# Two-layer attention and expert kernel: second weight loads two turns earlier, a float16 sort, and weight splits a turn behind

**Trace summary.** One profiled execution on the slowest core, in us unless ns is written; L12 is line 12 of the kernel. 1 busy time (PEld: TensorE's weight loads), 2 busy tenths in 40 slices (PEclk: granted clock), 3 DMA queues, 4 the chain that ended last, 5 costly groups with the idle time before them and its releaser, 6 DMA issues.

```text
span 208.9 us, 3276 instructions; the slowest of 8 cores (202.9 to 208.9 us)
## 1 busy us (share of the span) xinstructions
PE 141.8 (68%) x1291; PEld 75.4 (36%) x1291; DVE 106.9 (51%) x237; ACT 90.8 (43%) x131; POOL 65.3 (31%) x63
## 2 busy tenths in 40 slices
PE   4599995999897740009900794674888977788581
PEld 1245432344443520001600163353334754555340
DVE  2789895403275660002230126965558589555843
ACT  2275943137568460000540047744211385877710
POOL 7300422000513482000740050948002130876700
PEclk9969986599999585555995599767579999999976
DMA  5999999994131319970179002003000000000001
GB/s 159 226 331 333 309 322 358 331 329 130 43 109 53 100 30 296 270 307 3 49 191 384 28 35 69 0 5 100 1 3 0 2 0 3 0 3 0 3 0 50
DMA packets 5646, 25.93 MB, mean 124 GB/s; under 512 B 640, under 2 KB 896, under 8 KB 3712
## 3 DMA queue, kind: packets, MB, share of 16 engines
q1 hardware_dynamic: 4464, 17.87, 27.3%
q0 software_dynamic: 1168, 7.86, 11.4%
HBM read 24.42 MB, written 1.31 MB: 123 GB/s over the span
## 4 chain that ended last, share of the span: by engine, by line
PE 37%; DVE 19%; DMA 16%; POOL 10%; issue 9%; ACT 7%; DVEq 0%; POOLq 0%
DMA w_exp<-in_w_exp,spare_at 12%; PE psBW L1423 7%; POOL p_lo L533 5%; PE psS L1167 4%; PE psBW L1167 4%; DVE qs L1046 3%; PE psBW L1407 3%; POOL w_exp L506 3%; DMA x<-in_x 2%; PE psT L1181 2%; ACT w_qkv L567 2%; DVE w_qkv L754 2%; PE psS L1234 2%; PE psO L1291 2%; DMA ffn<-y_rows,slot_at 2%
## 5 line engine op out<-in xcount | busy, mean ns | idle before, releaser
L533 POOL TENSOR_TENSOR p_lo<-p,p_hi 128x1536 f16<-128x1536 f32 (+2 forms) x11 | 29.1, 2644 | 83.8 <-PE psO L1295 56.3
L1046 DVE TENSOR_REDUCE qs<-psS 128x2 f16<-128x512 f32 (+1 forms) x40 | 26.2, 691 | 46.1 <-PE psS L1234 37.9
L1423 PE MATMUL psBW<-w_exp,slots 128*32 128x512 f32 x128 | 19.0, 694 | 30.8 <-DMA w_exp<-in_w_exp,spare_at 30.8
L666 ACT ACTIVATE qmT<-psT 128x512 f16<-128x512 f16 (+1 forms) x16 | 7.8, 490 | 47.8 <-PE psT L1181 47.8
L754 DVE SCALAR_TENSOR_TENSOR w_qkv<-slots,w_qkv 128x1024 f16<-128x1024 f32 x11 | 15.9, 1444 | 13.9 <-ACT w_qkv L567 13.8
L677 ACT ACTIVATE p_hi<-psBW 128x1536 f16<-128x1536 f32 (+1 forms) x14 | 17.7, 1264 | 5.6 <-PE psBW L1264 5.6
L685 ACT ACTIVATE p<-psBW 128x1536 f32<-128x1536 f32 (+1 forms) x16 | 19.9, 1241 | 0.0
L1423 PEld LDWEIGHTS psBW<-w_exp,slots 128*32 128x32 f32 x128 | 3.2, 116 | 36.1 <-issue 35.5
L1291 PE MATMUL psO<-vs,p_hi 128*128 128x17 f16 x144 | 12.8, 174 | 3.7 <-POOL p_lo L533 3.6
L1291 PEld LDWEIGHTS psO<-vs,p_hi 128*128 128x128 f16 x144 | 11.8, 100 | 8.6 <-POOL p_lo L533 4.5
L567 ACT ACTIVATE w_qkv<-slots 128x1024 f16<-128x1024 f32 x11 | 11.6, 1052 | 7.1 <-DMA slots<-in_w_qkv 7.1
(11 more groups left out here) (224 smaller groups left out, 318.6 us busy)
## 6 DMA issues: line engine op xcount, KB each, us to landing
w_exp<-in_w_exp SPq DMA_DIRECT2D x8, 1024.0 KB, 20.3
slots<-in_w_qkv SPq DMA_DIRECT2D x6, 512.0 KB, 9.6
slots<-in_w_o SPq DMA_DIRECT2D x4, 512.0 KB, 12.1
slots<-in_w_q SPq DMA_DIRECT2D x2, 512.0 KB, 15.3
y_rows<-y SPq DMA_DIRECT2D x4, 256.0 KB, 2.0
x<-in_x SPq DMA_DIRECT2D x1, 512.0 KB, 4.9
slots<-in_w_kv SPq DMA_DIRECT2D x1, 512.0 KB, 26.4
slots<-in_bias SPq DMA_DIRECT2D x1, 256.0 KB, 5.1
```

The costliest lines, as they stand in the source:

```text
L533: pool.tensor_tensor(low_place(x)[:, 0:w], exact_place(x)[:, 0:w], high_place(x)[:, 0:w], ALU.subtract).then_inc(s["p_lo"], 1)
L1046: dve.tensor_reduce(out, src, AX.X, ALU.max, negate=True).then_inc(s["s_max"], 1)
L1423: last_ = pe.matmul(ps[UNIT * j:UNIT * (j + 1), :], sortedT[:, c, UNIT * u:UNIT * (u + 1)], w_exp[:, w, 512 * c:512 * (c + 1)], start=c == ...
```

**Timings so far.**

| what | value |
| --- | --- |
| time, median of 3 runs | 210.25 us (209.5 to 213.38) |
| profiled execution: its own time | 210.65 us |
| profiled execution: span of the slowest core | 208.9 us (cores 202.9 to 208.9) |
| PE busy | 141.8 us (68%) |
| DVE busy | 106.9 us (51%) |
| ACT busy | 90.8 us (43%) |
| POOL busy | 65.3 us (31%) |
| granted TensorE clock, mean | 0.820 on the slowest core |
| DMA moved | 25.93 MB, 124 GB/s mean |

**Computes.**

```python
x = L0_attn_x                                     # (4, 256, 512)
xn = layernorm(x)
s = attention0(xn)                                # 32 heads of 16, causal, rotary
g = silu(ffn0(xn))
x = x + s * g
xn = layernorm(x)
s = attention1(xn)                                # 32 heads, 8 key/value heads
g = silu(lora_ffn1(xn))                           # top 2 of 4
return x + s * g

def ffn0(x):                                      # 8 experts, 512 x 512, one for each token
    selected = argmax(softmax(xf @ gate_w.T + gate_b))
    for j in range(8):
        yj = xf @ expert_w[j].T + expert_b[j]
        out = out + where((selected == j)[:, None], yj, 0.0)
```

**Modification.** The second loads of expert matrices (`spare` 2 and 3) move from turns 3 and 4 to turns 1 and 2, and the computation of their addresses (`spare_at`) from ahead of turn 0 to its last gap. The sort multiplies two float16 parts of the normalized input (`rows16`, made by a new job `rows` on ScalarE and VectorE, scaled by 16) by a float16 `place`, and its four results go to four banks, 3, 4, 5 and 0. VectorE's split of a weight piece moves behind the maxima and key copies of the turn after ScalarE's; the last piece of `w_o1` is then split in turn 8.

```diff
--- before.py
+++ after.py
@@ -136,8 +136,9 @@
 
         sortedT = slots[:, 4:6, :].rearrange("p s (c n) -> p (s c) n", c=2)
         y = sb("y", [P, PASSES, C])
-        place = y[:, 0:TILES, :]
-        iota = y[:, TILES, :]
+        place = y[:, 0, :].bitcast(F16).rearrange("p (t n) -> p t n", t=TILES)
+        iota = y[:, 1, :]
+        rows16 = y[:, 2:4, :].bitcast(F16).rearrange("p a (t n) -> p a t n", t=TILES)
         qmT = sb("qmT", [P, PAIRS, SEQ], F16)
         p32 = sb("p32", [P, 4 * 512])
 
@@ -192,7 +193,7 @@
             attn at_ps at_hi at_lo out th gated weighed"""
         one = """const x_in x_out w_hi w_lo ones made masks rot cosx swap flags
             mid_raw chosen chosen_T chosenT ffn_bias ffn_in resid
-            below iota ranks sort placed slot_at spare_at sorted_ps sorted unit_ps y y_out ffn_back w_exp w_spare2 w_spare3
+            rows_hi rows_lo below iota ranks sort placed slot_at spare_at sorted_ps sorted unit_ps y y_out ffn_back w_exp w_spare2 w_spare3
             t1 q_t k_t s_ps s_max t2 qm_t st p32 p_hi p_lo p_lo_rest pv recip
             r_bias r_exp r_first r_sel r_eg r_sum r_rec r_gate mid mid_hi mid_lo mid_ps midT delta v_ps final
             queries1 keys1 q_in k_in off_diag"""
@@ -292,13 +293,13 @@
 
         U = [[("pass", g, half) for half in range(2)] for g in range(PASSES)]
         W = [("weights", i) for i in range(N + 1)]
-        start = [("norm0", 0), ("norm0", 1), W[1], ("turn", 0, 0), W[2], ("turn", 0, 1), ("keep_warm", 8), W[5], ("flags",), ("proj", 0, 0, 0), ("small", 0), ("choose", 0), W[6],
+        start = [("norm0", 0), ("norm0", 1), ("rows",), W[1], ("turn", 0, 0), W[2], ("turn", 0, 1), ("keep_warm", 8), W[5], ("flags",), ("proj", 0, 0, 0), ("small", 0), ("choose", 0), W[6],
                  ("proj", 0, 1, 0), ("stack", 0, 0, 0), W[7], ("proj", 0, 0, 1), ("stack", 0, 1, 0), W[8], ("rank",), ("proj", 0, 1, 1),
                  ("stack", 0, 0, 1), ("proj", 0, 0, 2), ("stack", 0, 1, 1), ("proj", 0, 1, 2)]
-        lead = [("chosen",), ("spare_at",)]
-        beside0 = [[[("sort", 0), ("sort", 1)], [("sort", 2), ("sort", 3)], []], [[U[0][0]], [U[0][1]], []], [[U[1][0]], [U[1][1]], []],
-                   [[], [], [("spare", 2)]], [[U[2][0]], [U[2][1]], [("spare", 3)]], [[U[3][0]], [U[3][1]], []], [[], [], [("clear_keys",)]], [[], [], [("back",)]],
-                   [[], [("bias", 1)], [("gate", 1)]], [[], [("bias", 0)], [W[N], ("out0", 1)]], [[], [], [("gate", 0)]]]
+        lead = [("chosen",)]
+        beside0 = [[[("sort", 0), ("sort", 1)], [("sort", 2), ("sort", 3)], [("spare_at",)]], [[U[0][0]], [U[0][1]], [("spare", 2)]], [[U[1][0]], [U[1][1]], [("spare", 3)]],
+                   [[], [], []], [[U[2][0]], [U[2][1]], []], [[U[3][0]], [U[3][1]], []], [[], [], [("clear_keys",)]], [[], [], [("back",)]],
+                   [[], [("bias", 1)], [W[N - 1], ("gate", 1)]], [[], [("bias", 0)], [W[N], ("out0", 1)]], [[], [], [("gate", 0)]]]
         between = [("out0_rest", 1), ("out0", 0), ("out0_rest", 0), ("keep_warm", 5), ("weigh", 1), ("resid", 1), ("var", 1), ("weigh", 0), ("norm1", 1), ("resid", 0), ("var", 0),
                    ("turn", 1, 1), ("keep_warm", 6), ("norm1", 0), ("proj", 1, 1, 0), ("turn", 1, 0), ("stack", 1, 1, 0), ("proj", 1, 1, 1),
                    ("proj", 1, 0, 1), ("stack", 1, 1, 1), ("stack", 1, 0, 1), ("queries", 0),
@@ -309,7 +310,7 @@
 
 
         bank_of = [psW, psS[:, 0, :], psS[:, 1, :], psB[:, 0, :], psB[:, 1, :], psB[:, 2, :], psO[:], psT[:]]
-        OFF_PE = ("spare_at", "spare", "clear_keys", "back", "norm0", "flags", "norm1", "weigh", "var", "gate", "gates", "add", "weights", "stack", "resid", "choose")
+        OFF_PE = ("rows", "spare_at", "spare", "clear_keys", "back", "norm0", "flags", "norm1", "weigh", "var", "gate", "gates", "add", "weights", "stack", "resid", "choose")
 
         def on_pe(x):
             return x[0] not in OFF_PE
@@ -323,8 +324,8 @@
                 if x[0] in ("out0", "out0_rest"):
                     out.append((out0_bank(x[1]), *x))
                     continue
-                if x[0] == "pass":
-                    out.append((0, *x))
+                if x[0] in ("pass", "sort"):
+                    out.append((0 if x[0] == "pass" else (3, 4, 5, 0)[x[1]], *x))
                     continue
                 out.append((order[i % len(order)], *x))
                 i += on_pe(x)
@@ -615,12 +616,17 @@
 
                     act.wait_ge(s["chosen_T"], 1)
                     act.activation(chosenT[:], half[0:EXPERTS, 0:SEQ], ACT.Copy, scale=XS).then_inc(s["chosenT"], 1)
+                elif kind == "rows":
+                    for t in range(TILES):
+
+                        act.wait_ge(s["xn0"], t + 1)
+                        act.activation(rows16[:, 0, t, :], xn[:, t, :], ACT.Copy, scale=XS).then_inc(s["rows_hi"], 1)
                 elif kind == "sort":
                     c, = at
 
                     act.wait_ge(s["sorted_ps"], c + 1)
                     act.wait_ge(s["w_lo"], SLOTS)
-                    act.activation(sortedT[:, c, :], ps, ACT.Copy).then_inc(s["sorted"], 1)
+                    act.activation(sortedT[:, c, :], ps, ACT.Copy, scale=1.0 / XS).then_inc(s["sorted"], 1)
                 elif kind == "pass" and at[1] == 1:
                     g = at[0]
 
@@ -908,6 +914,12 @@
                     split(*at)
                 elif kind == "norm0":
                     norm_x(0, *at)
+                elif kind == "rows":
+                    for t in range(TILES):
+
+                        dve.wait_ge(s["rows_hi"], t + 1)
+                        dve.scalar_tensor_tensor(out=rows16[:, 1, t, :], in0=xn[:, t, :], scalar=XS, in1=rows16[:, 0, t, :],
+                                                 op0=ALU.mult, op1=ALU.subtract).then_inc(s["rows_lo"], 1)
                 elif kind == "flags":
                     flags()
                 elif kind == "var":
@@ -1090,6 +1102,7 @@
                         maxima(turn(k))
                         if turn(k + 1) is not None:
                             k_turned(turn(k + 1))
+                        split(split_by[k])
                     for x in mine[0]:
                         job(*x)
                     if k == GROUPS - 1:
@@ -1102,8 +1115,6 @@
                         chunk_lo(turn(k - 3))
                     for x in mine[1]:
                         job(*x)
-                    if k < GROUPS:
-                        split(split_by[k + 1])
                     for x in mine[2]:
                         job(*x)
 
@@ -1403,8 +1414,10 @@
                     c, = at
 
                     pe.wait_ge(s["placed"], 1)
-                    for t in range(TILES)[0 if lo == 0 else 1:TILES if hi == STEPS else 1]:
-                        last_ = pe.matmul(ps, xn[:, t, c * P:(c + 1) * P], place[:, t, :], start=t == 0, stop=t == TILES - 1)
+                    pe.wait_ge(s["rows_lo"], TILES)
+                    steps = [(t, a) for t in range(TILES) for a in range(2)]
+                    for t, a in steps[0 if lo == 0 else 2:len(steps) if hi == STEPS else 2]:
+                        last_ = pe.matmul(ps, rows16[:, a, t, c * P:(c + 1) * P], place[:, t, :], start=(t, a) == steps[0], stop=(t, a) == steps[-1])
                     if hi == STEPS:
                         last_.then_inc(s["sorted_ps"], 1)
                 elif kind == "pass":
```

**After the run.** The edit saved 16.2% of the run time.

The changed kernel takes 177.75 us (median of 10 runs, 175.19 to 179.33) where the kernel before takes 210.51 us beside it; the ratio is 0.838, with a 95% interval of 0.832 to 0.844. Some executions take longer, most of them with one die at a lower TensorE clock: the ratios and the times of the experiments come from the others, while 177.75 us is the median of all ten (176.3 us without the longer ones).

A forecast was written before the change was run, and what follows sets the result against it. Mid-kernel, TensorE's 30.8 us of waiting for late-issued expert matrices was taken as the bound. About 25 us there and 7 us upstream make 32 us, less 1 us at the start and 1 us at the end: 180 us, range 173 to 189 us.

The forecast's parts named there:

- Main cause: Mid-kernel, TensorE waits 30.8 us for expert matrices; issuing both sets two turns earlier was to remove about 25 us.
- The loads: Second expert loads, issued when pass 0 ends near 50.5 us; waits of about 4 us (pass 2) and 2 us (pass 3) left.
- the landing: Pass 2's expert matrices, issued at once when pass 0 ends near 50.5 us, were to land at 71 us.
- Pass 2 reached sooner: Upstream of pass 2: cheaper sort saves 4 to 5 us, later splits 3 us; reached at 67 to 68 us, not 75.2.
- The start: Kernel start: 1 us lost, as new float16 parts take ScalarE and VectorE ahead of the first projections.
- The end: Kernel end: 1 us lost, where a split moves behind the last turn.
- The splits ahead of pass 3: VectorE splits of 1.2 us ahead of the maxima in three turns; a turn behind they no longer wait, 3 us gained.
- The other side: Rival: earlier loads hold GpSimd 5 us before low parts, collide with staged weights; time near 208 us; slower: 0.01 chance.

**Why the prediction was right.**

**Main cause.** TensorE had stood for 30.8 us, waiting for expert matrices that GpSimd asked for two turns later than it could. With the two loads moved alone the kernel took 188.0 us instead of 212.2 us, 24.2 us less; with all of the change but them it took 201.5 us, 21 us more than with them (180.7 us, on another chip). So the place of the loads is 21 to 24 us of the 32.8 us, and the rest, 10.7 us by itself, is sort and splits for the most part. Put back one at a time, against 180.7 us, the sort cost 3.4 us and the splits 3.8 us; where the remaining 3 to 4 us lie was not separated (the banks of the sort and the place of the address computation stayed as changed), and the changed kernel itself differs by 2 to 3 us between measurements. The prediction said 180 us, with 25 of 32 us from the loads; 177.75 us came.

**The loads.** Forecast: issued at the end of pass 0, near 50.5 us, landed at 71 us, 4 us and 2 us of wait left. Measured on the slowest core: pass 0 ended at 50.8 us, the first load was issued at 51.7 us, pass 2 started at 74.7 us, and 7.8 us and 3.1 us of wait were left. The step that failed in size was the landing, taken as 20 us from the row of before. It took 23 us, because more stood in the DMA queues. From 51.73 to 74.55 us they moved 5.7 MB: the four matrices are 4.19 MB, the three behind them had had 0.3 MB, and sorted results going out and staged weights coming in were 1.19 MB. Before, the 20 us had carried the same 4.19 MB and only 0.52 MB beside them. With all of the change but the early loads there was next to nothing beside them (0.03 MB), and they landed 18.4 us after the first issue. The three matrices behind hardly slow the four: with those three left out the wait ahead of pass 2 was 5.0 us in the mean of the cores, against 5.6 us. Their own cost lies ahead of pass 3: left out, the kernel took 5.8 us less. The Trainium skill (DMA: Bandwidth & Descriptors, Queues, rings and completion order) says that each DMA engine goes round between the queue rows that have work, packet by packet. The queue records agree: over the same 22.8 us SyncE's queue moved 1.19 MB beside GpSimd's 4.51 MB. No run took the staged loads alone away.

**Pass 2 reached sooner.** Forecast: 67 to 68 us, by a cheaper sort and by splits that no longer stand in the way. It was 66.8 us on the slowest core, 75.3 us before. The sort did as said: 16 records in 4.2 us on TensorE (0.88, 1.46 and 1.89 us) for 8.8 us. With the sort alone put back to float32, pass 0 began at 48.8 us instead of 44.9 to 47.1 us, and the time was some 3.4 us longer.

**The start.** Forecast: 1 us given back, for work of ScalarE and VectorE. On the slowest core the first projections ended at 17.77 us instead of 16.86 us, though the normalized input had come 1.2 us sooner in this execution, so it was 2 us. Most of that is the clock and not the work that was forecast: the twelve products began sooner (13.60 us instead of 14.11 us) and took 4.17 us instead of 2.75 us. From 15.6 to 17.8 us the granted clock was 0.50, after TensorE had stood for 2.24 us; in the kernel before it was 1.00 from 14 to 17 us. How much of this belongs to the change is open: these products took over 4 us on five of the eight cores of the changed kernel, but also on two of the kernel before and on four with the float32 sort put back.

**The end.** This step had the wrong sign for the stretch behind pass 3 as a whole: 1 us was to be lost where a split moves behind the last turn. With the splits together again, 85.3 us followed the end of pass 3; with them apart 80.2 us (medians of the cores). The loss at the very end, if there is one, is inside the 80.2 us and was not measured by itself. The prediction counted a split at its usual 1.2 us and placed its gain in three turns upstream of the second loads. In turn 7 of the kernel before, a split begins inside GpSimd's subtraction and takes 3.4 us, with the maxima of the next turn waiting behind it; moved behind the maxima it takes 1.2 us and nobody waits. In turn 6 its 1.2 us and ScalarE's 1.1 us stood in the chain too.

**How the sum came so close.** On the slowest core the span fell by 32.3 us, where the forecast had 30 us (32 us less the 2 us given back): pass 2 was reached 8.4 us sooner, the two waits were 19.9 us shorter, the way from pass 2 to the end of pass 3 without its wait 1.4 us, and what follows 2.7 us. The wait was forecast 5 us too short; behind pass 3 a loss of 1 us was forecast where 2.7 us were won on this core and 3.4 us in the median. That the misses nearly cancel is luck, and the range of 173 to 189 us would have held either one alone.

**The splits ahead of pass 3.** With them together pass 2 is reached 24.4 us after pass 0 starts, with them apart 22.1 to 22.9 us: some 2 us of the 3 us forecast. By the end of pass 3 they are worth less, since the wait for the loads stands in between; put back, they cost about 3.8 us in all, nearly all of it behind pass 3.

**The other side.** It was feared that the issues, about 5 us of GpSimd, would delay the low parts and that the loads would collide with the staged weights. The issues ran from 51.7 to 56.5 us, and the low parts began at 56.75 us, after 0.23 us in which GpSimd stood idle until TensorE's values released them. The staged weights did collide with the loads: they are part of the reason why the matrices landed 3 us late.

**What to carry to other kernels.**

Where an engine waits for a transfer, look at what releases its issue, and in which queue the issue stands behind other work: two list entries moved were worth 24 us here. After such a move the wait is set by the bytes that the DMA queues move meanwhile, so count them, other transfers' included, before a duration from an emptier queue is used again: 20 us became 23 us here. Look also for an instruction that takes several times its usual length while another engine works. When other engines wait for what stands behind it, that longer time is its real price, and moving it behind that work can be worth more than its usual 1.2 us.

**What was not expected of the hardware.**

With the splits put back, a VectorE split of 128x1024 with two operands in SBUF took 1.22 us by itself and 3.38 us when begun 0.8 us into a 3.10 us subtraction of GpSimd, ending 1.07 us after it, as if it had only begun about then. Once that subtraction was over, GpSimd's memset (107.12 to 108.92 us) did not hold it. In the kernel before it is the same on all eight cores (3.3 to 3.4 us), and the split of turn 3 meets a subtraction in the same way (3.6 to 3.7 us). The Trainium skill (SBUF — State Buffer, SBUF: two separate sides) describes an exclusive lock on a port pair that VectorE shares with GpSimd, which for an operation with two SBUF inputs counts only against a GpSimd operation that reads SBUF; both observations agree with it. In the changed kernel another pair meets, a VectorE share of the low parts in turn 8, which took 0.96 us in turn 7:

```profile
106.01 0.96 DVE L1084 TENSOR_TENSOR p_lo<-p,p_hi 128x768 f16<-128x768 f32 x1 [0.34 <-PE psO L1306]
...
110.17 3.12 DVE L1084 TENSOR_TENSOR p_lo<-p,p_hi 128x768 f16<-128x768 f32 x1
```

```profile
109.86 0.95 POOL L514 DMA_INDIRECT ffn<-y_rows,slot_at  x1 [0.27 <-PE psO L1306]
110.83 1.64 POOL L534 TENSOR_TENSOR p_lo<-p,p_hi 128x768 f16<-128x768 f32 x1
```

It begins while GpSimd issues an indirect load, is recorded as under way when GpSimd's own subtraction begins, and ends 0.8 us after that subtraction; TensorE waits 3.0 us for it. By the page's description whichever of the two starts first keeps the ports until it ends; here the one recorded as starting first ended last, so this pair does not agree with it as recorded, and what the issue of the indirect load has to do with it is not shown. Core 4 shows the same (2.85 us); on cores 0 to 3 the share begins inside the subtraction and takes 2.04 us, and on cores 5 and 6 it is not held. This is a cost of the new order.
